# A decoder layer on one core: the scan's decays move from PSUM to SBUF, a bank joins the planner

## Chip, core and metric

One Trainium2 chip, one core. The metric is the device time of one execution in microseconds. One core runs five engines with queues of their own: TensorE (PE, matmuls), VectorE (DVE), ScalarE (ACT), GpSimd (POOL) and SyncE (SP, which here issues DMAs). They meet only through semaphores.

## What is computed

A decoder layer on x (4 batches x 512 tokens x 512) in three residual parts: latent attention, a selective state-space block driven by a second input, and a mixture of experts.

```
x = x + attention(layernorm(x))            # latent, rope, causal, 64 wide
x = x + ssm(ctx, layernorm(x))             # gate z = layernorm(x)
x = x + moe(layernorm(x))                  # 32 experts, top 4, plus a shared expert

# ssm, per batch: 512 channels, 16 states each, 512 time steps
u  = silu(conv4(in_proj(ctx)) + conv_b)
dt, B, C = softplus(dt_proj(...)), x_proj rows
state[t] = state[t-1] * exp(dt[t] * A) + dt[t] * u[t] * B[t]
y[t]     = sum over the 16 states of state[t] * C[t]
out      = (y + D * u) * silu(z)
```

## The kernel before

The work comes in three stages: a prologue that prepares batch 0, a scan stage, and an expert stage (its own block, with its own PSUM banks) behind a barrier.

**The scan stage** runs 4 phases (batches) of 64 steps. A step k is one (channel group of 128, state) pair: time lies along the free axis, so one instruction scans 128 channels x 512 time steps. Per step:
- ScalarE writes the decay exp(dt * A) (L788), one step ahead (AHEAD_ACT = 1), into one of two PSUM banks, `decay_ps = banks[0:2]` (L312). It waits until scan k - 2 is done (N_DA = 2).
- POOL multiplies `dtu` by the broadcast B (L597), two steps ahead, into `scan_in`, a ring of three in SBUF. It waits until scan k - 3 is done.
- VectorE runs the scan (L1119, `tensor_tensor_scan`) from `decay_ps` and `scan_in` into `state` (SBUF), and `times_c` (L1107), which multiplies the state by the C row that PE broadcast into PSUM (`cb_ps`, banks 2 and 3, L1309).
- PE sums the 16 products of a channel group with an identity matmul into `y_ps`, bank 4 (L1317).

**Side work.** All other work of the layer for the neighbouring batches is laid between these steps by a planner that runs when the kernel is built (`_plan`, L94). It places chains of tasks on (engine, step) slots by costs (ROOM per engine and step), lags between engines and wished steps. A chain that starts on PE needs a PSUM bank from `GENERAL = (5, 6, 7)` for some steps; if none is free the chain is moved on by a step, and among free ones the bank that was idle longest is taken. Each engine emits its tasks in the order of the plan, and PE waits for the reader of a bank's previous user. The plan is one period of 64 steps, the same for each batch.

Tasks that the prediction speaks of:
- `conv` (L826, VectorE, three per channel group), `conv_tanh` (L674, ScalarE, into the SBUF tile `cth`), `u_gate` (L831, VectorE, from `cth` and `u`).
- softplus of dt: `e_rest` (L538) and `log1p` (L543) on POOL, `dt` (L863) on VectorE.
- `qk_rolled` (read at L922), `attn_out` (read at L950), `earlier` (read at L1059), `y_T` (read at L972), `ffn_gate_lo`, the first half of a shared-expert matmul.
- `scatter` (L580): POOL writes the descriptors of 16 indirect DMAs per batch that store the normed rows for the experts.

**Once**, at step 16 of the prologue phase, PE folds two weight products into banks 0 and 2 and ScalarE copies them out (L625; matmuls at L1144).

In the routing (`route`), `kept2` is written and read in tasks 7 and 8, `prod` from task 16 on.

Of the kernel before, what the change touches and what calls it, by code (L numbers as in the profile page):

```python
# [17 lines left out]
ACT = mybir.ActivationFunctionType  # L18
# [5 lines left out]
P = 128  # L24
B, T, D = 4, 512, 512
TT = T // P
KD = D // P
DC, DCTX, NS, RK = 64, 256, 16, 16
DI = 512
CH = DI // P  # L30
E, TOPK, G, CAP = 32, 4, 4, 128
# [12 lines left out]
N_DA, N_CB, N_DBU, N_H, N_HC, N_DT = 2, 2, 3, 2, 3, 7  # L44
# [33 lines left out]
ROOM = {"pe": 2.6, "act": 2.6, "dve": 1.3, "pool": 1.5}  # L78
LAG = {"dve": {"dve": 0.5, "act": 1, "pool": 1, "pe": 1}, "act": {"dve": 1, "act": 0, "pool": 1, "pe": 1},
       "pool": {"dve": 0.5, "act": 0.5, "pool": 0, "pe": 1}, "pe": {"dve": 1, "act": 1, "pool": 1, "pe": 0}}  # L80
GENERAL = (5, 6, 7)


FIRST_GATE, ATTENTION = 4, -64
# [191 lines left out]
def decoder_layer(nc, x, ctx_t, lat_w, comp_w, qk_w, in_w, xp_w, dtp_w, chan, gate_w, token_b,  # L276
                  shared_w, expert_w, const_f, const_b, out, rows_dram):
    stack = ExitStack()
    with stack:
# [20 lines left out]
        folded = sem("folded")  # L300
# [6 lines left out]
        with ExitStack() as first:  # L307
            def sb(name, shape, dt=F32):
                return first.enter_context(nc.sbuf_tensor(name, shape, dt))

            banks = [first.enter_context(nc.psum_tensor(f"bank{i}", [P, 512], F32)) for i in range(8)]
            decay_ps, cb_ps, y_ps = banks[0:2], banks[2:4], banks[4]  # L312


            cmp_w = sb("cmp_w", [P, 2 * DC + 2])
# [50 lines left out]
            dt_of = lambda b, c: dt_ring[:, (b * CH + c) % N_DT, :]  # L366

            upad = sb("upad", [P, T + 3])
            cth = sb("cth", [P, T])
            xd = sb("xd", [DC, T])  # L370
            bc_parts = sb("bc_parts", [96, 2, T], BF16)

# [27 lines left out]
            score = sb("score", [P, TT, E])  # L400
            score_b = sb("score_b", [P, TT, E])
            kept = sb("kept", [P, TT, E])
            kept2 = sb("kept2", [P, TT, E])
            m8 = sb("m8", [P, TT * G, 8])
            gs8 = sb("gs8", [P, TT, 8])
            g8 = sb("g8", [P, TT, 8])
# [4 lines left out]
            eif = sb("eif", [P, TT * TOPK])  # L411
            hot = sb("hot", [P, TT * TOPK, E])
            prod = sb("prod", [P, TT * TOPK, E])
            chosen = sb("chosen", [P, TT, E], BF16)
            seen = sb("seen", [P, E], BF16)
            wraw = sb("wraw", [P, TT * TOPK])
# [187 lines left out]
            def _(act):  # L604
# [17 lines left out]
                def fold():  # L622
                    act.wait_ge(weights_in, 16 * 6)
                    act.wait_ge(weff_psum, 1)
                    nc.scalar.copy(weff[:, :, :], banks[0][:, 0:KD * DC].rearrange("p (k c) -> p k c", c=DC)).then_inc(folded, 1)  # L625
                    act.wait_ge(weff_psum, 2)
                    nc.scalar.copy(wout[:, :], banks[2][0:DC, :]).then_inc(folded, 1)

                    act.wait_ge(folded, 2)
# [147 lines left out]
                for phase in range(-1, B + 2):  # L777
                    for step in range(STEPS):
                        if (phase, step) == FOLD_AT:
                            fold()  # L780
                        k = phase * STEPS + step + AHEAD_ACT
                        if 0 <= k < NK:
                            b, c, n = k // STEPS, k % STEPS // NS, k % NS
                            if k >= N_DA:
                                act.wait_ge(S["scan"], k - N_DA + 1)
                            if n == 0:
                                act.wait_ge(*done("dt", b, c))
                            nc.scalar.activation(decay_ps[k % N_DA][:, :], dt_of(b, c), ACT.Exp,  # L788
                                                 scale=a_neg[:, c, n:n + 1]).then_inc(S["decay"], 1)
                        for task, b, i in side_work("act", phase, step):  # L790
                            tasks[task](b, i)

            @block.vector
            def _(dve):
# [314 lines left out]
                for phase in range(-1, B + 2):  # L1109
                    for step in range(STEPS):  # L1110
                        if (phase, step) == FOLD_AT:
                            fold()
                        k = phase * STEPS + step
                        if 0 <= phase < B:
                            dve.wait_ge(S["decay"], k + 1)
                            dve.wait_ge(S["scan_in"], k + 1)
                            if k >= N_H:
                                dve.wait_ge(S["times_c"], k - N_H + 1)
                            V.tensor_tensor_scan(state[:, k % N_H, :], decay_ps[k % N_DA][:, :], scan_in[:, k % N_DBU, :],  # L1119
                                                 0.0, ALU.mult, ALU.add).then_inc(S["scan"], 1)  # L1120
                        for task, b, i in side_work("dve", phase, step):
                            tasks[task](b, i)
                        if 0 <= k - 1 < NK:
                            times_c(k - 1)
                        for task, b, i in side_work("dve", phase, step + 0.5):
                            tasks[task](b, i)

            @block.tensor
            def _(pe):
# [10 lines left out]
                def fold():  # L1140

                    pe.wait_ge(weights_in, 16 * 6)
                    for k in range(KD):
                        last = MM(banks[0][:, k * DC:(k + 1) * DC], lat[:, k * P:(k + 1) * P], cmp_w[:, 0:DC], start=True, stop=True)  # L1144
                    last.then_inc(weff_psum, 1)
                    pe.wait_ge(lat_summed, 1)
                    MM(banks[2][0:DC, :], cmp_w[:, DC:2 * DC], lat[:, D:2 * D], start=True, stop=True).then_inc(weff_psum, 1)
# [456 lines left out]
```

## Time and profile before

| | us |
|---|---|
| median of 3 runs (lowest, highest) | 1271.46 (1268.99, 1272.13) |
| profiled execution, its own time | 1271.19 |
| its span | 1269.3 |
| busy: PE, VectorE, ScalarE, POOL | 978.3, 845.0, 421.4, 568.5 |
| prologue, scan stage, its tail, expert stage | 99.7, 828.3, 79.0, 262.3 |

The stage limits are the first scan's start (99.7), the last scan's end (928.0) and the expert stage's first load of weights (about 1007). In the rows below an instruction is named by engine, line, operation and tiles (output<-inputs); `bank` is a PSUM bank, all other tiles named here are in SBUF. A row of the timeline has start and duration in us; brackets hold the idle time before it and what ended it.

### The profile page before, as it was taken

The page shows a single profiled execution, that of the slowest core. Times are in us where ns is not written, and L with a number is a line of the kernel's source. Part 1 is how long each engine was busy: PE and PEld are TensorE (multiplying, and loading weights), DVE is VectorE, ACT ScalarE, POOL GpSimd, SP SyncE. Part 2 cuts the span into 40 slices and gives each one's busy share as a digit, 9 for nine tenths or more (in the row PEclk, how much of TensorE's full clock was granted, in tenths as well). Part 3 has the DMA queues.
Part 4 walks back from the last instruction along what each step waited for, and adds up shares of the span by engine and source line. Part 5 has one row for each costly group of instructions (what it writes and reads, how often), then busy time and mean ns, then how long its engine had stood idle before and what let it go on. Part 6 is the DMA issues. An engine that isn't in the chain of part 4 may idle for free. (4 is left out here: it accounts for less than half of the span.)

```text
span 1269.3 us, 10671 instructions
## 1 busy us (share of the span) xinstructions
PE 978.3 (77%) x2682; PEld 429.6 (34%) x2682; DVE 845.0 (67%) x1497; ACT 421.4 (33%) x725; POOL 568.5 (45%) x514
## 2 busy tenths in 40 slices
PE   3479677778798796779889667979759598888882
PEld 1143222333342342234234323434244243443341
DVE  4427888868899887889988788989845122222221
ACT  3435335434443433444443344323220021111110
POOL 0433457655354586444468754437711311221112
PEclk8557777868897997889799899989879898898897
DMA  3270001100020121002001200011101499898873
GB/s 113 86 262 1 17 0 30 38 0 1 1 67 17 57 88 56 1 1 67 17 17 69 80 1 1 17 34 46 44 0 52 150 337 316 265 324 266 264 215 42
DMA packets 35700, 109.74 MB, mean 86 GB/s; under 512 B 7200, under 2 KB 7904, under 8 KB 31552
## 3 DMA queue, kind: packets, MB, share of 16 engines
q1 hardware_dynamic: 25920, 97.79, 21.2%
q0 software_dynamic: 9728, 11.37, 5.3%
q8 instruction: 19, 0.31, 0.1%
q14 instruction: 33, 0.27, 0.1%
HBM read 84.67 MB, written 38.80 MB: 97 GB/s over the span
## 5 line engine op out<-in xcount | busy, mean ns | idle before, releaser
L597 POOL TENSOR_TENSOR scan_in<-dtu,b_all 128x512 f32<-128x512 f32 x256 | 344.7, 1347 | 336.9 <-DVE state L1119 334.9
L1119 DVE TENSOR_TENSOR_SCAN state<-bank,scan_in 128x512 f32<-128x512 f32 x256 | 311.8, 1218 | 25.2 <-ACT bank L788 8.0
L1317 PE MATMUL bank<-state_c,cf 128*128 128x512 f32 x512 | 312.5, 696 | 4.7 <-DVE ybuf L960 3.7
L1309 PE MATMUL bank<-bc_parts,cb 96*128 96x512 bf16 x256 | 111.6, 437 | 157.5 <-DVE state_c L1107 156.7
L788 ACT ACTIVATE bank<-dt_ring,a_neg 128x512 f32<-128x512 f32 x256 | 174.9, 689 | 167.7 <-DVE state L1119 167.6
L1107 DVE TENSOR_TENSOR state_c<-state,bank 128x512 f32<-128x512 f32 x256 | 171.6, 671 | 0.7 <-PE bank L1309 0.4
L1525 POOL DMA_INDIRECT out<-ex_out,ex_token x32 | 49.4, 1545 | 214.5 <-DVE ex_out L1512 170.6
L1422 PE MATMUL ex_bank<-ex_w,ex_rowsT 128*128 128x512 f32 x256 | 130.5, 636 | 3.4 <-DMA ex_w<-expert_w 2.7
L1309 PEld LDWEIGHTS bank<-bc_parts,cb 96*128 96x128 bf16 x256 | 25.8, 101 | 310.5 <-DVE state_c L1107 287.5
L1279 PE MATMUL bank<-xT,shw 128*128 128x512 f32 x256 | 125.7, 623 | 1.1 <-DVE turn_c L1088 0.8
L1317 PEld LDWEIGHTS bank<-state_c,cf 128*128 128x128 f32 x512 | 112.6, 223 | 38.1 <-issue 25.2
L1512 DVE COPY ex_out<-ex_bank 128x512 f32<-128x512 f32 x32 | 22.1, 692 | 154.6 <-DMA out<-ex_out,ex_token 150.5
L580 POOL DMA_INDIRECT rows_dram<-rowx,slot_i x64 | 66.5, 1039 | 54.3 <-DVE slot_i L1074 39.9
L1279 PEld LDWEIGHTS bank<-xT,shw 128*128 128x128 f32 x256 | 51.3, 204 | 69.6 <-issue 67.7
L1422 PEld LDWEIGHTS ex_bank<-ex_w,ex_rowsT 128*128 128x128 f32 x256 | 49.4, 204 | 53.3 <-issue 50.3
L702 ACT COPY b_all<-bank 128x512 f32<-128x512 f32 x64 | 36.6, 589 | 76.1 <-PE bank L1172 76.0
L1447 PE MATMUL ex_bank<-ex_w,ex_hT 128*128 128x512 f32 x128 | 60.8, 597 | 0.5 <-ACT ex_hT L1476 0.5
L1292 PE MATMUL bank<-shw,turn_c 128*128 128x512 f32 x128 | 59.3, 593 | 2.2 <-DMA shw<-shared_w 1.3
L1476 ACT COPY ex_hT<-ex_bank 128x256 f32<-128x256 f32 x32 | 11.9, 373 | 132.6 <-PE ex_bank L1437 132.6
L826 DVE SCALAR_TENSOR_TENSOR u<-upad,chn_w,u 128x512 f32<-128x512 f32 x48 | 42.1, 878 | 17.1 <-ACT u L648 16.8
L1154 PE MATMUL bank<-xr,inw 128*128 128x512 f32 x64 | 36.3, 706 | 7.2 <-DMA cb<-const_b 7.2
L1437 PE MATMUL ex_bank<-ex_cid,ex_h 128*128 128x128 f32 x64 | 14.0, 304 | 33.0 <-DVE ex_h L1504 33.0
(170 smaller groups left out, 1158.8 us busy)
## 6 DMA issues: line engine op xcount, KB each, us to landing
ex_w<-expert_w SPq DMA_DIRECT2D x32, 1536.0 KB, 8.7
shw<-shared_w SPq DMA_DIRECT2D x24, 512.0 KB, 4.0
rows_dram<-rowx SPq DMA_DIRECT2D x1, 8448.0 KB, 28.4
ex_rows<-rows_dram SPq DMA_DIRECT2D x32, 264.0 KB, 4.5
xr<-x_in SPq DMA_DIRECT2D x16, 256.0 KB, 2.7
base<-x_in SPq DMA_DIRECT2D x4, 1024.0 KB, 5.7
out<-base SPq DMA_DIRECT2D x16, 256.0 KB
xr<-ctx_t SPq DMA_DIRECT2D x4, 512.0 KB, 5.7
```

Of the source, the lines that this page charges most:

```text
L580: nc.gpsimd.indirect_dma_start(out=rows_dram, out_offset=bass.IndirectOffsetOnAxis(ap=slot_i[:, j:j + 1], axis=0), in_=rowx[:, j // TOPK, ...
L597: nc.gpsimd.tensor_tensor(scan_in[:, k % N_DBU, :], dtu[:, c, :], b_all[:, n, :], ALU.mult).then_inc(S["scan_in"], 1)
L788: nc.scalar.activation(decay_ps[k % N_DA][:, :], dt_of(b, c), ACT.Exp, scale=a_neg[:, c, n:n + 1]).then_inc(S["decay"], 1)
L1107: V.tensor_tensor(state_c[:, k % N_HC, :], state[:, k % N_H, :], cb_ps[k % N_CB][:, :], ALU.mult).then_inc(S["times_c"], 1)
L1119: V.tensor_tensor_scan(state[:, k % N_H, :], decay_ps[k % N_DA][:, :], scan_in[:, k % N_DBU, :], 0.0, ALU.mult, ALU.add).then_inc(S["scan" ...
L1279: last = MM(ps[:, :], shw[:, f % 2, which, k * P:(k + 1) * P], xT[:, k, :], start=(k == 0), stop=(k == KD - 1))
L1292: last = MM(ps[:, :], hT[:, f, t * P:(t + 1) * P], sh_down[:, f * D:(f + 1) * D], start=(f == 0), stop=(f == KF - 1))
L1309: MM(cb_ps[k % N_CB][:, :], pick[:, NS + n:NS + n + 1].to_broadcast([96, P]), bc_parts[:, b % 2, :], start=True, stop=True).then_inc(S["c_ ...
L1317: MM(y_ps[:, :], ident, state_c[:, k % N_HC, :], start=(n == 0), stop=(n == NS - 1)).then_inc(S["state_sum"], 1)
L1422: last = MM(hid_ps[j % N_X][:, :], rowsT[:, j % N_X, k * P:(k + 1) * P], wts[:, j, k * F2:(k + 1) * F2], start=(k == 0), stop=(k == KD - 1))
L1447: last = MM(down_ps[j % N_X][:, :], hT[:, j % N_X, k * P:(k + 1) * P], wts[:, j, KD * F2 + k * D:KD * F2 + (k + 1) * D], start=(k == 0), s ...
L1525: nc.gpsimd.indirect_dma_start(out=out, out_offset=bass.IndirectOffsetOnAxis(ap=tok[:, j:j + 1], axis=0), in_=ob[:, j % N_X, :], in_offset ...
```

## The change

The decays go to a new SBUF tile `decay` of two buffers. Of the two PSUM banks that this frees, bank 1 joins the planner's general banks (four instead of three), and bank 0 becomes `cth`, the output of `conv_tanh`, whose SBUF tile goes away. The folded weights pass through bank 3 instead of bank 0. `kept2` becomes a part of `prod`, which saves SBUF. No wait, no count of instructions and no size changes; the planner, with a fourth bank to give, may lay its chains in another order.

```diff
-GENERAL = (5, 6, 7)
+GENERAL = (1, 5, 6, 7)
...
-            decay_ps, cb_ps, y_ps = banks[0:2], banks[2:4], banks[4]
+            cth, cb_ps, y_ps = banks[0], banks[2:4], banks[4]
...
-            cth = sb("cth", [P, T])
+            decay = sb("decay", [P, N_DA, T])
...
-            kept2 = sb("kept2", [P, TT, E])
...
             prod = sb("prod", [P, TT * TOPK, E])
+            kept2 = prod[:, 0:TT, :]
...
-                    nc.scalar.copy(weff[:, :, :], banks[0][:, 0:KD * DC].rearrange("p (k c) -> p k c", c=DC)).then_inc(folded, 1)
+                    nc.scalar.copy(weff[:, :, :], banks[3][:, 0:KD * DC].rearrange("p (k c) -> p k c", c=DC)).then_inc(folded, 1)
...
-                            nc.scalar.activation(decay_ps[k % N_DA][:, :], dt_of(b, c), ACT.Exp,
+                            nc.scalar.activation(decay[:, k % N_DA, :], dt_of(b, c), ACT.Exp,
                                                  scale=a_neg[:, c, n:n + 1]).then_inc(S["decay"], 1)
...
-                            V.tensor_tensor_scan(state[:, k % N_H, :], decay_ps[k % N_DA][:, :], scan_in[:, k % N_DBU, :],
+                            V.tensor_tensor_scan(state[:, k % N_H, :], decay[:, k % N_DA, :], scan_in[:, k % N_DBU, :],
                                                  0.0, ALU.mult, ALU.add).then_inc(S["scan"], 1)
...
-                        last = MM(banks[0][:, k * DC:(k + 1) * DC], lat[:, k * P:(k + 1) * P], cmp_w[:, 0:DC], start=True, stop=True)
+                        last = MM(banks[3][:, k * DC:(k + 1) * DC], lat[:, k * P:(k + 1) * P], cmp_w[:, 0:DC], start=True, stop=True)
```

## Rows read from the trace of the kernel before

**Rows 1.** Windows by stage: us; busy PE, PEld, DVE, ACT, POOL; clock; DMA.
```profile
99.70:928.00 828.30, 666.45 (x1814) 279.06 (x1814) 718.80 (x1139) 332.03 (x555) 472.79 (x419) 0.87 0.09 29
1007.00:1269.30 262.30, 201.93 (x576) 96.10 (x576) 60.82 (x192) 42.86 (x96) 49.45 (x32) 0.88 0.80 257
```

**Rows 2.** Page, costliest groups: busy us, mean ns; idle before, releaser.
```profile
L597 POOL TENSOR_TENSOR scan_in<-dtu,b_all 128x512 f32<-128x512 f32 x256 | 344.7, 1347 | 336.9 <-DVE state L1119 334.9
```

**Rows 3.** Timeline, VectorE, POOL and ScalarE in dense steps, first and last.
```profile
113.12 1.27 POOL L597 TENSOR_TENSOR scan_in<-dtu,b_all 128x512 f32<-128x512 f32 x1 [0.97 <-DVE state L1119]
113.75 1.22 DVE L1119 TENSOR_TENSOR_SCAN state<-bank,scan_in 128x512 f32<-128x512 f32 x1
...
920.98 1.22 DVE L1119 TENSOR_TENSOR_SCAN state<-bank,scan_in 128x512 f32<-128x512 f32 x1
...
922.12 0.66 DVE L1107 TENSOR_TENSOR state_c<-state,bank 128x512 f32<-128x512 f32 x1
922.23 0.69 ACT L788 ACTIVATE bank<-dt_ring,a_neg 128x512 f32<-128x512 f32 x1 [1.24 <-DVE state L1119]
922.28 1.27 POOL L597 TENSOR_TENSOR scan_in<-dtu,b_all 128x512 f32<-128x512 f32 x1 [0.67 <-DVE state L1119]
...
922.91 1.22 DVE L1119 TENSOR_TENSOR_SCAN state<-bank,scan_in 128x512 f32<-128x512 f32 x1
```

**Rows 4.** Lines L1119 and L1079: count, duration min/median/max in ns.
```profile
L1119 DVE TENSOR_TENSOR_SCAN state<-bank,scan_in x256: 1197/1223/1226, 99.7 to 926.8; 128x512 f32<-128x512 f32 x128
...
L1079 DVE SCALAR_TENSOR_TENSOR fth<-fth,bank x16: 660/682/689, 367.1 to 980.0; 128x512 f32<-128x512 f32 x16
```

**Rows 5.** Timeline, a product between two VectorE operations with two SBUF operands.
```profile
331.21 0.67 DVE L831 SCALAR_TENSOR_TENSOR u<-cth,u 128x512 f32<-128x512 f32 x1
331.37 1.63 POOL L597 TENSOR_TENSOR scan_in<-dtu,b_all 128x512 f32<-128x512 f32 x1 [0.93 <-DVE state L1119]
331.79 1.75 DVE L826 SCALAR_TENSOR_TENSOR u<-upad,chn_w,u 128x512 f32<-128x512 f32 x1
```

**Rows 6.** Timeline, first scan that starts while another product runs.
```profile
100.96 1.26 POOL L597 TENSOR_TENSOR scan_in<-dtu,b_all 128x512 f32<-128x512 f32 x1 [14.11 <-DVE state L1119]
...
101.97 1.21 DVE L1119 TENSOR_TENSOR_SCAN state<-bank,scan_in 128x512 f32<-128x512 f32 x1
```

**Rows 7.** Timeline, scans beside `e_rest` and `log1p` of POOL.
```profile
632.72 1.27 POOL L538 TENSOR_TENSOR turn_b<-turn_a,turn_b 128x512 f32<-128x512 f32 x1 [0.36 <-DVE turn_b L859]
633.37 1.22 DVE L1119 TENSOR_TENSOR_SCAN state<-bank,scan_in 128x512 f32<-128x512 f32 x1
...
662.90 1.72 POOL L543 TENSOR_TENSOR turn_b<-turn_a,turn_b 128x512 f32<-128x512 f32 x1
663.41 1.21 DVE L1119 TENSOR_TENSOR_SCAN state<-bank,scan_in 128x512 f32<-128x512 f32 x1
```

**Rows 8.** Timeline, descriptors of two scatters beside VectorE's work.
```profile
440.79 1.50 POOL L580 DMA_INDIRECT rows_dram<-rowx,slot_i  x1 [0.19 <-issue]
441.08 0.68 DVE L863 SCALAR_TENSOR_TENSOR dt_ring<-dt_ring,turn_b 128x512 f32<-128x512 f32 x1
441.68 1.21 DVE L1119 TENSOR_TENSOR_SCAN state<-bank,scan_in 128x512 f32<-128x512 f32 x1
...
444.42 1.02 POOL L580 DMA_INDIRECT rows_dram<-rowx,slot_i  x1 [0.16 <-issue]
```

**Rows 9.** Groups by line, ScalarE, an SBUF-to-SBUF form with two pointer operands.
```profile
L638 ACT ACTIVATE gx<-base,nb,rs 128x512 f32<-128x512 f32 x16 | 12.0, 800 | 0.0
```

**Rows 10.** Waits of VectorE, scan stage: us in total, times, longest.
```profile
DVE base L972 <- PE bank L1176: 12.5, 9, 2.2
...
DVE turn_a L922 <- PE bank L1208: 7.9, 3, 3.6
...
DVE ybuf L960 <- PE bank L1317: 0.5, 1, 0.5
```

**Rows 11.** Timeline, PE at the half clock, two `state_sum` passes.
```profile
399.92 0.61 PE L1309 MATMUL bank<-bc_parts,cb 96*128 96x512 bf16 x1 [0.64 <-DVE state_c L1107]
...
400.32 1.92 PE L1317 MATMUL bank<-state_c,cf 128*128 128x512 f32 x2
```

## The prediction

> **What bounds the kernel now.** I read the busy time by stage first. The scan stage, 828.3 us of the 1269.3 us span, has VectorE busy for 718.8 us of it, PE for 666.5 and POOL for 472.8; the expert stage that follows takes 262.3 us and holds nothing that the change touches [rows 1]. The chain of waits only reaches back into the expert stage, so it says nothing about the scans, and the rest of the reading is the timeline of the scan stage. Then the groups: POOL makes 256 products `scan_in` (L597), 344.7 us, and nearly all its idle time before them ends with a scan [rows 2]. Then one dense stretch, where a step has no side work: scan, `times_c`, scan, at 1.93 us per step (920.98 to 922.91). The reader is to see in it that POOL starts its next product 0.08 us after a scan ends and takes 1.27 us, so that it ends 0.64 us into the next scan. The two engines overlap in every such step [rows 3]. VectorE is the bound of this stage, and the overlap with POOL is what keeps its steps that short.
>
> **The scan's new operands.** Now the scan reads one operand from PSUM (decay) and one from SBUF (`scan_in`). After the change it reads both from SBUF, as POOL's product does. What the trace shows of such pairs:
> - With at most one SBUF operand VectorE doesn't notice POOL: the 256 scans last 1197 to 1226 ns whatever POOL does, and the 16 `fth<-fth,bank` operations 660 to 689 ns [rows 4].
> - With two SBUF operands the one that comes second is held until the first is through. `u_gate` (L831) has both in SBUF, starts 0.16 us before a product and takes its usual 0.67 us; the product then lasts 1.63 us instead of 1.27. The next `conv` (L826) starts while this product runs and lasts 1.75 us; it ends at 333.54, 0.54 us after the product (333.00) [rows 5].
>
> The Trainium skill, "SBUF — State Buffer", section "Who interferes with whom", states the same as a rule: a VectorE instruction with two SBUF inputs contends with a GpSimd instruction that reads SBUF, and the loser blocks fully. By that rule, the trace agrees.
>
> So I expect a scan that meets a running product to wait for its end. How much of the scan's 1.22 us is left then? `u_gate` needs 0.67 us alone and the held `conv` 0.54 us after its release, so some 0.12 us of the fixed part passes under the wait. A held scan then ends 1.10 us after the product. The skill's words, that the loser blocks fully, could be read as the whole 1.22 us after the release; that would add 0.12 us for each of the 82 scans counted below, 10 us in all, and the row of the `conv` speaks against it.
>
> **Part 1, scans held by products and by POOL's other full-width work.** I went through all 256 scans of the timeline and took, where a 128x512 TENSOR_TENSOR of POOL was running at the scan's start, its end minus the scan's start minus 0.12 us. The 44 scans that follow a step with a scatter are kept for part 2. In the rest:
> - 42 scans meet a product with 0.60 to 0.66 us to go, from 113.75 to 922.91; each is held 0.515 us: 21.7 us [rows 3].
> - 28 scans meet a product at another point, the first at 101.97 with 0.25 us to go (held 0.13), the rest up to 0.74 us: 8.5 us in sum [rows 6].
> - 5 scans meet an `e_rest` (L538), as at 633.37, held 0.50 us: 2.5 us. 7 meet a `log1p` (L543), as at 663.41 where it has 1.21 us to go, held 1.08 us: 7.6 us [rows 7].
>
> Sum: 82 scans, 40.3 us. The geometry repeats after the change, because POOL's product starts from the end of the scan before it, late or not: a dense step becomes 1.10 + 0.08 + 1.27 = 2.45 us instead of 1.93.
>
> **Part 2, steps with a scatter.** `rows_dram` descriptors (L580) take 1.02 us beside a scan as it is now. Beside a two-SBUF operation they are stopped as well: the one that starts at 440.79 takes 1.50 us and ends 0.54 us after the `dt` (L863) that ran from 441.08 to 441.76 [rows 8]. With a two-SBUF scan I take it that the descriptor work, issued as the scan begins, is stopped until the scan's end, needs 0.54 us more, and only then comes the product. Such a step can't be shorter than 1.10 + 0.54 + 0.05 + 1.27 = 2.96 us. Over the 44 steps, from the scan at 441.68 on, what is missing to 2.96 us is 17.0 us in sum; with the bound of a dense step, 2.45 us, it is 5.7 us. The row of the stopped scatter is nearest, so 17.0.
>
> **Part 3, what the change gives back.** `u_gate` now reads `cth` from PSUM and no longer stops the product; in 6 places a held `conv` follows directly and ends 0.36 us earlier [rows 5]: -2.2 us. ScalarE writes the decay to SBUF: 0.69 us each, after which it idles 1.24 us in a dense step [rows 3]. Its slowest SBUF-to-SBUF form of this size, with two pointer operands, takes 0.80 us [rows 9], so the price is between 0 and 0.11 us, under that idle time: nothing. If that cover were gone it would be 28 us over 256. The Trainium skill, "ScalarE: Activation LUTs", section "Step-by-step: what each stage is for", says that ScalarE writes to PSUM faster than to SBUF, which points the same way as that bound and changes no term. The fold in bank 3 runs once, before the first `c_bcast` needs the bank; `kept2` over `prod` adds no wait, since `prod` is written only nine routing steps later.
>
> **Part 4, the fourth general bank.** Worked through by its own rules, the planner of before moves 9 of its 72 bank chains on for want of a bank, 11 steps in all (two `ffn_gate_lo`, `attn_out`, `qk_rolled`, `earlier` and others). Those can go back, and which engine step they fall on changes. The total work stays. The waits of VectorE that such chains could shorten are, for example, 7.9 us on `qk_rolled` (L922) [rows 10]; I bound the effect by 5 us either way and take zero.
>
> **Part 5, what absorbs.** The parts 1 to 3 make 40.3 + 17.0 - 2.2 = 55.1 us. VectorE's waits for PE in the scan stage, eight groups from L972 with 12.5 us down to L960 with 0.5 us, make 43.2 us [rows 10]. Where PE is behind on its own work, a held scan is paid from such a wait. Most follow work that itself hangs on the scan, so I take a fifth, 8 us; the bounds are 0 and 25. Net +47 us.
>
> **The time.** The profiled execution took 1271.2 us with a span of 1269.3 us, and the median of the three runs is 1271.5: 1271.2 + 47 = 1318 us.
>
> **The rivals.**
> - *The scan isn't held.* The rows that show the holding are scalar_tensor_tensor and tensor_tensor forms; a scan takes 1.22 us for 512 elements where those take 0.67, and may leave room on the port or read its operands in another way. Then POOL costs nothing, 2.2 us come back from `u_gate` and up to 5 us from the bank: 1264 to 1273 us, likeliest 1267, faster. It decides from the point where the held time per scan falls under 0.02 us. Against it: every two-SBUF operation of the trace that meets a running product is held. Chance 0.12, split evenly between faster and within 0.3%.
> - *VectorE's waits swallow more.* Scatters hold as little as in the lower bound (5.7) and 20 us are absorbed: 40.3 + 5.7 - 2.2 - 20 = 24, so 1295 us. For it: VectorE idles 109.5 us in this stage (828.3 - 718.8). Chance 0.18.
> - *PE loses its clock.* PE idles more in a dense step, and at the half clock (1.2 GHz) two `state_sum` matmuls take 1.92 us [rows 11], with a `c_bcast` of 0.61 beside them 2.53 us, more than the 2.45 us of the held step. In 86 dense or scatter steps that is 0.08 us each, 7 us, plus what the shared expert's matmuls lose. With nothing absorbed: 1271 + 55 + 7 + 10 = 1343 us. Chance 0.15.
> - *Forecast.* As worked out above, 1295 to 1343 around 1318. Chance 0.55.
>
> **The numbers.** 1318 us is the likeliest. The range 1289 to 1344 leaves out the rival without holding (0.12) and some 0.08 on both sides. Faster by over 0.3% (about what a measurement can tell from no change): 0.06; within 0.3%: 0.06; slower: 0.88.
>
> **What would show it.** In the changed kernel the scans should no longer all last 1.2 us: those that start during a product should read 1.6 to 1.8 us, their ends 1.10 us behind the product's, and no scan should run through a product's end. A dense step should read 2.45 us. The scan group's busy time should rise by some 40 us plus part of the scatter term; POOL's products that start behind an already running scan should be longer than 1.27 us. Stages before and behind the scans should stay within a few microseconds. If the scans still read 1.22 us beside products, the first rival holds; if they are held but the stage grows by under 30 us, part 5 was too small; if PE's granted clock falls below the 0.87 of before in the scan stage [rows 1], it is the third.

## The result and the profile after

| | median, us | runs, us | profiled execution, us | its span | granted clock |
|---|---|---|---|---|---|
| before | 1270.4 | 1262.3 to 1278.1 (10) | 1271.2 | 1269.3 | 0.85 |
| after | 1316.5 | 1304.7 to 1323.7 (10) | 1321.8 | 1320.0 | 0.84 |

The changed kernel is slower: ratio 1.0362, 95% interval 1.0323 to 1.0401, 46.1 us by the medians. Forecast were 1318 us and a range from 1289 to 1344.

The windows by stage of the changed kernel (length; busy time and instructions of PE, PEld, DVE, ACT, POOL; granted clock; DMA share; GB/s): all before the scan stage, the scan stage (from 105.7 to 982.0; the window is set 0.2 us late), and from where the experts run.

```profile
0.00:105.90 105.90, 51.28 (x132) 25.29 (x133) 39.71 (x73) 40.70 (x68) 28.63 (x43) 0.63 0.39 138
105.90:982.20 876.30, 684.55 (x1809) 282.40 (x1807) 787.05 (x1133) 337.36 (x548) 533.04 (x419) 0.84 0.08 28
...
1061.00:1320.00 259.00, 201.31 (x575) 94.31 (x573) 60.16 (x189) 42.91 (x96) 49.45 (x32) 0.92 0.79 257
```

Beside [rows 1]: the scan stage went from 828.3 to 876.3 us and VectorE's busy time in it from 718.8 to 787.1. The first scan starts 6.0 us later (99.7 to 105.7), and what lies behind the last scan became 3.3 us shorter (341.3 to 338.0 us). So the 50.7 us by which the span grew are 6.0 + 48.0 - 3.3. The profiled execution is among the slower ones of the changed kernel, 5.3 us above its median, which is why its span grew by more than the 46.1 us.

The costliest groups on the page of the changed kernel (busy us, mean ns; idle before, releaser):

```profile
L597 POOL TENSOR_TENSOR scan_in<-dtu,b_all 128x512 f32<-128x512 f32 x256 | 359.5, 1408 | 324.4 <-DVE state L1119 323.0
L1119 DVE TENSOR_TENSOR_SCAN state<-decay,scan_in 128x512 f32<-128x512 f32 x256 | 383.7, 1499 | 20.9 <-ACT decay L788 3.3
...
L788 ACT ACTIVATE decay<-dt_ring,a_neg 128x512 f32<-128x512 f32 x256 | 183.1, 720 | 219.3 <-DVE state L1119 219.2
...
L580 POOL DMA_INDIRECT rows_dram<-rowx,slot_i x64 | 93.9, 1466 | 49.0 <-DVE slot_i L1074 36.5
```

The scans took 311.8 us before and take 383.7, the products 344.7 [rows 2] and now 359.5. By line L1119 the scans last 1183 ns at least, 1226 in the median and 3122 at most, where the highest before was 1226 [rows 4]: 120 of them last over 1300 ns. The 64 scatters went from 66.5 to 93.9 us.

The end of the scan stage in the timeline of the changed kernel (start us, us, engine, line; in brackets the idle time before), which answers to [rows 3]:

```profile
970.86 1.27 POOL L597 TENSOR_TENSOR scan_in<-dtu,b_all 128x512 f32<-128x512 f32 x1 [1.16 <-DVE state L1119]
971.49 1.72 DVE L1119 TENSOR_TENSOR_SCAN state<-decay,scan_in 128x512 f32<-128x512 f32 x1
973.13 0.66 DVE L1107 TENSOR_TENSOR state_c<-state,bank 128x512 f32<-128x512 f32 x1
...
973.29 1.27 POOL L597 TENSOR_TENSOR scan_in<-dtu,b_all 128x512 f32<-128x512 f32 x1 [1.16 <-DVE state L1119]
973.92 1.72 DVE L1119 TENSOR_TENSOR_SCAN state<-decay,scan_in 128x512 f32<-128x512 f32 x1
```

The scan at 971.49 meets a product that ends at 972.13 and itself ends at 973.21, 1.08 us later; from scan to scan the step is 2.43 us where it was 1.93. POOL starts its next product 0.08 us after the scan, as before. This is the picture that was forecast (1.10 and 2.45 us).

The long dense stretch looks different. The same view of VectorE and POOL:

```profile
251.26 4.34 POOL L597 TENSOR_TENSOR scan_in<-dtu,b_all 128x512 f32<-128x512 f32 x2
...
253.09 1.44 DVE L1119 TENSOR_TENSOR_SCAN state<-decay,scan_in 128x512 f32<-128x512 f32 x1
253.42 4.33 POOL L597 TENSOR_TENSOR scan_in<-dtu,b_all 128x512 f32<-128x512 f32 x2
...
254.46 0.66 DVE L1107 TENSOR_TENSOR state_c<-state,bank 128x512 f32<-128x512 f32 x1
255.25 1.44 DVE L1119 TENSOR_TENSOR_SCAN state<-decay,scan_in 128x512 f32<-128x512 f32 x1
```

(A row with x2 holds two products that follow each other at once.) Here the scan at 253.09 waits for the end of the product before it, lasts 1.44 us and ends at 254.53. The next product starts 0.33 us into this scan and waits for its end in turn: two such products fill 4.33 us, 2.17 us each where one alone takes 1.27. Each engine is released by the other, and the step is 2.15 us (253.09 to 255.25). Of the changed kernel's steps 16 lie between 2.39 and 2.45 us, and only 8 are left at 1.93, where 58 were.

The waits of VectorE in the scan stage of the changed kernel (total us, times, longest), for [rows 10]:

```profile
DVE bank L931 <- PE bank L1219: 19.3, 13, 2.6
DVE base L950 <- PE bank L1237: 16.5, 6, 4.5
...
DVE base L972 <- PE bank L1176: 4.5, 6, 1.5
...
DVE turn_a L922 <- PE bank L1208: 2.8, 3, 1.3
```

The waits of before on L972 and L922 (12.5 and 7.9 us) went down to 4.5 and 2.8; L931 and L950 have 35.8 us now, where they had 12.1. In all VectorE idles 89.3 us in this stage (876.3 - 787.1) after 109.5.

### The profile page after: what moved, and what is told of

Same layout as the page of the kernel before. It is cut to its first block and busy times, and to the rows that moved or that the text cites. A ratio compares the mean times of both kernels' runs of the same rounds, so it can differ in the third digit from the quotient of the medians.

```text
span 1320.0 us, 10670 instructions
## 1 busy us (share of the span) xinstructions
PE 993.2 (75%) x2682; PEld 430.9 (33%) x2682; DVE 914.0 (69%) x1497; ACT 428.7 (32%) x725; POOL 628.5 (48%) x514
## 5 line engine op out<-in xcount | busy, mean ns | idle before, releaser
L597 POOL TENSOR_TENSOR scan_in<-dtu,b_all 128x512 f32<-128x512 f32 x256 | 359.5, 1408 | 324.4 <-DVE state L1119 323.0
L1119 DVE TENSOR_TENSOR_SCAN state<-decay,scan_in 128x512 f32<-128x512 f32 x256 | 383.7, 1499 | 20.9 <-ACT decay L788 3.3
L1317 PE MATMUL bank<-state_c,cf 128*128 128x512 f32 x512 | 325.1, 722 | 3.5 <-DVE ybuf L960 2.2
L1309 PE MATMUL bank<-bc_parts,cb 96*128 96x512 bf16 x256 | 115.5, 452 | 187.5 <-DVE state_c L1107 186.1
L788 ACT ACTIVATE decay<-dt_ring,a_neg 128x512 f32<-128x512 f32 x256 | 183.1, 720 | 219.3 <-DVE state L1119 219.2
L1107 DVE TENSOR_TENSOR state_c<-state,bank 128x512 f32<-128x512 f32 x256 | 170.9, 668 | 0.3 <-issue 0.2
L1317 PEld LDWEIGHTS bank<-state_c,cf 128*128 128x128 f32 x512 | 117.5, 232 | 34.1 <-issue 20.9
L580 POOL DMA_INDIRECT rows_dram<-rowx,slot_i x64 | 93.9, 1466 | 49.0 <-DVE slot_i L1074 36.5
L1292 PE MATMUL bank<-shw,turn_c 128*128 128x512 f32 x128 | 62.7, 622 | 2.0 <-DMA shw<-shared_w 1.1
L826 DVE SCALAR_TENSOR_TENSOR u<-upad,chn_w,u 128x512 f32<-128x512 f32 x48 | 40.3, 839 | 13.0 <-ACT u L648 12.7
```

Of the source, the lines that this page charges most:

```text
L580: nc.gpsimd.indirect_dma_start(out=rows_dram, out_offset=bass.IndirectOffsetOnAxis(ap=slot_i[:, j:j + 1], axis=0), in_=rowx[:, j // TOPK, ...
L597: nc.gpsimd.tensor_tensor(scan_in[:, k % N_DBU, :], dtu[:, c, :], b_all[:, n, :], ALU.mult).then_inc(S["scan_in"], 1)
L788: nc.scalar.activation(decay[:, k % N_DA, :], dt_of(b, c), ACT.Exp, scale=a_neg[:, c, n:n + 1]).then_inc(S["decay"], 1)
L1107: V.tensor_tensor(state_c[:, k % N_HC, :], state[:, k % N_H, :], cb_ps[k % N_CB][:, :], ALU.mult).then_inc(S["times_c"], 1)
L1119: V.tensor_tensor_scan(state[:, k % N_H, :], decay[:, k % N_DA, :], scan_in[:, k % N_DBU, :], 0.0, ALU.mult, ALU.add).then_inc(S["scan"], 1)
L1292: last = MM(ps[:, :], hT[:, f, t * P:(t + 1) * P], sh_down[:, f * D:(f + 1) * D], start=(f == 0), stop=(f == KF - 1))
```

## The experiments

Theory A is the forecast: a scan with two SBUF operands is held until POOL's product is through, and that alone makes the kernel slower. The rivals: B, it is the planner's order with four banks; C, the scan is slower from SBUF whatever POOL does; D, the scatters carry most of it. The median and the ratio to the kernel before are over all executions, the last three columns are of the profiled one; "held" is the sum of what scans last over 1218 ns each. The profiled execution of noscatter_before took 9.9 us more than its median, that of pool_write 8.0 more and that of one_cb 7.5 less, so small differences between stages say nothing.

| kernel | median, us | ratio (95%) | scan stage, us | held, us | scans over 1300 ns |
|---|---|---|---|---|---|
| three_banks | 1328.2 | 1.0442 (1.0394 to 1.0491) | 892.3 | 75.6 | 124 |
| mixed_3banks | 1300.6 | 1.0235 (1.0187 to 1.0283) | 860.7 | 39.8 | 62 |
| pool_write | 1247.2 | 0.9811 (0.9766 to 0.9857) | 801.7 | 23.5 | 25 |
| one_psum_decay | 1261.5 | 0.9921 (0.9886 to 0.9956) | 818.7 | 0 | 0 |
| noscatter_before | 1262.5 | 0.9963 (0.9938 to 0.9987) | 831.8 | 0 | 0 |
| noscatter_after | 1288.3 | 1.0149 (1.0086 to 1.0212) | 848.1 | 55.4 | 122 |
| one_decay_3banks | 1277.5 | 1.0056 (1.0023 to 1.0090) | 836.4 | 0 | 0 |
| one_cb | 1263.5 | 0.9928 (0.9898 to 0.9959) | 810.6 | 0 | 0 |
| halves | 1316.0 | 1.0363 (1.0295 to 1.0431) | 867.8 | 50.8 | 101 |
| five_banks | 1257.8 | 0.9916 (0.9881 to 0.9950) | 813.9 | 0 | 0 |

**three_banks**: the changed kernel with the planner's banks, and so its order, of before.

```diff
-GENERAL = (1, 5, 6, 7)
+GENERAL = (5, 6, 7)
```

> The changed kernel with the planner's general banks set back to three (bank 1 stays unused); decays in SBUF and cth in PSUM as in the change. The order of all instructions is then that of before. Theory 1 (POOL's reads hold the two-SBUF scan, the bank is neutral): 1311 to 1322 us, scan group still about 384 us busy, scans up to 2.3 us long and longer beside scatters; the first scan starts near 99.7 us again instead of 105.9. Rival (the new order of the work costs the time): 1270 to 1285 us although the scans are held.

1328.2 us, 58.0 above the 1270.2 of the kernel before beside it and above the 1311 to 1322 that a bank without effect would give. Its window of the scan stage (98.1 to 990.5, the window 0.3 us late), with the columns of the first one above, and two groups of its page:

```profile
98.40:990.70 892.30, 693.38 (x1814) 287.86 (x1812) 791.75 (x1138) 337.72 (x555) 524.51 (x419) 0.84 0.08 27
```

```profile
L1119 DVE TENSOR_TENSOR_SCAN state<-decay,scan_in 128x512 f32<-128x512 f32 x256 | 386.7, 1511 | 17.9 <-issue 0.7
...
L580 POOL DMA_INDIRECT rows_dram<-rowx,slot_i x64 | 96.4, 1506 | 53.0 <-DVE slot_i L1074 39.5
```

The order is that of before, so this is the kernel on which the forecast's terms can be read one by one. The stage grew by 64.0 us, VectorE's busy time by 73.0, its idle time fell from 109.5 to 100.6. B falls: the order of four banks takes 11.7 us off the damage and causes none of it.

**mixed_3banks**: that kernel again, but the even decays go to PSUM and only the odd ones to SBUF.

```diff
-            decay = sb("decay", [P, N_DA, T])
+            cth = sb("cth", [P, T])
+            decay_sb = sb("decay_sb", [P, T])
+            decay = (banks[0], decay_sb)
...
```

> Order of before (three general banks), cth in SBUF; of the two decay buffers one lies in a PSUM bank (even steps) and one in SBUF (odd steps). Theory 1: only odd scans are held, even ones read 1.20 to 1.23 us although they meet running products as often; about half of the cost, 1288 to 1300 us. Rival (something common to the changed kernel slows VectorE, such as ScalarE's slower decay or the new order): even and odd scans alike, time near 1270 or near 1316.

1300.6 us. The groups of the page by form:

```profile
L1121 DVE TENSOR_TENSOR_SCAN state<-decay_sb,scan_in 128x512 f32<-128x512 f32 x128 | 195.0, 1523 | 11.2 <-ACT decay_sb L790 1.7
L1121 DVE TENSOR_TENSOR_SCAN state<-bank,scan_in 128x512 f32<-128x512 f32 x128 | 155.7, 1217 | 7.9 <-ACT bank L790 0.2
```

Line L1121 in duration of the scans (count, min/median/max in ns):

```profile
L1121 DVE TENSOR_TENSOR_SCAN state<-bank,scan_in x128: 1198/1223/1225, 99.3 to 956.8; 128x512 f32<-128x512 f32 x128
L1121 DVE TENSOR_TENSOR_SCAN state<-decay_sb,scan_in x128: 1198/1225/2779, 101.6 to 958.7; 128x512 f32<-128x512 f32 x128
```

In one execution, beside the same POOL, none of the scans from PSUM lasts over 1225 ns, and 62 of those from SBUF last over 1300. C falls with the same execution: the 44 SBUF scans that meet no instruction of POOL last 1198 to 1226 ns, as those from PSUM do. Half the held time (39.8 of 75.6 us) goes with about half the loss (30.4 of 58.0 us).

**pool_write**: POOL's product becomes a memset of equal length, which writes SBUF and reads nothing. The scans get no fresh products.

```diff
-                            nc.gpsimd.tensor_tensor(scan_in[:, k % N_DBU, :], dtu[:, c, :], b_all[:, n, :],
-                                                    ALU.mult).then_inc(S["scan_in"], 1)
+                            if k:
+                                pool.wait_ge(S["scan_in"], k)
+                            nc.gpsimd.memset(spin, 0.0).then_inc(S["scan_in"], 1)
...
```

The parts left out fill `scan_in` with zeros once and give the memset rows of `b_all` into which ScalarE then no longer copies.

> The changed kernel, but POOL's product is left out: in its place a memset of 1408 elements, about as long (1.27 us), that reads nothing (the scans run on zeros). Theory 1 in its narrow form (what holds is a read of SBUF by POOL): scans beside it 1.22 us again, only those beside e_rest, log1p and the bias addition held, about 15 us of holding left beside scatter effects; 1265 to 1290 us. If any access of POOL holds the scan: scans 1.7 us as in the changed kernel and 1305 to 1320 us. If the scan from two SBUF operands or the slower decay is the cost by itself: 1305 to 1320 us with evenly long scans.

1247.2 us, less than the 1265 to 1290 that were expected. The timeline of this kernel, first beside a memset (L601), then beside a `log1p` (L545), then beside the descriptors of a scatter (L582):

```profile
111.73 1.27 POOL L601 MEMSET b_all<- 128x1408 f32 x1 [1.48 <-DVE state L1122]
112.45 1.23 DVE L1122 TENSOR_TENSOR_SCAN state<-decay,scan_in 128x512 f32<-128x512 f32 x1
...
433.41 1.62 POOL L545 TENSOR_TENSOR turn_b<-turn_a,turn_b 128x512 f32<-128x512 f32 x1
433.83 2.28 DVE L1122 TENSOR_TENSOR_SCAN state<-decay,scan_in 128x512 f32<-128x512 f32 x1
...
473.66 1.13 POOL L582 DMA_INDIRECT rows_dram<-rowx,slot_i  x1 [0.20 <-issue]
...
474.40 1.77 DVE L1122 TENSOR_TENSOR_SCAN state<-decay,scan_in 128x512 f32<-128x512 f32 x1
```

The scan at 112.45 runs through the end of the memset (113.00) in its usual 1.23 us; 61 scans that meet a memset and no other work of POOL last 1.20 to 1.23 us. The one at 433.83 meets an operation that reads, is held, and ends 1.08 us after it (435.03 to 436.11). All 25 scans over 1300 ns stand beside such a POOL operation or beside descriptors, none beside a memset alone. So it is the reading by POOL that holds a scan, not POOL being busy. The Trainium skill, "SBUF — State Buffer", section "Who interferes with whom", says that a GpSimd instruction that only writes SBUF doesn't contend with a VectorE instruction with two SBUF inputs; these rows agree. The kernel is faster than before for other reasons too: `conv` and `u_gate`, which have two SBUF operands in every version, aren't held by a memset either (`conv` took 42.1 us before and 35.5 here), and the planner has its fourth bank.

**one_psum_decay**: the decay back in PSUM but in one bank only; the other freed bank goes to the planner as in the changed kernel.

```diff
-N_DA, N_CB, N_DBU, N_H, N_HC, N_DT = 2, 2, 3, 2, 3, 7
+N_DA, N_CB, N_DBU, N_H, N_HC, N_DT = 1, 2, 3, 2, 3, 7
...
-            cth, cb_ps, y_ps = banks[0], banks[2:4], banks[4]
+            decay_ps, cb_ps, y_ps = banks[0], banks[2:4], banks[4]
...
-            decay = sb("decay", [P, N_DA, T])
+            cth = sb("cth", [P, T])
```

> A way to the fourth general bank without the SBUF operand: one decay buffer, in PSUM bank 0 (N_DA = 1), cth in SBUF, bank 1 general, order of the change. No scan is held (1.22 us each). The decay of step k+1 can start only when scan k has ended: 0.08 + 0.69 us, against 0.71 us to the next scan in a dense step, so about 0.1 us in each of some 65 dense steps and more where ScalarE is busy: 7 to 20 us. Theory 1 with a neutral bank: 1277 to 1292 us. If the fourth bank is worth something by itself: 1265 to 1275 us.

1261.5 us, 0.8% under the kernel before, and under both expectations. Its page:

```profile
L1119 DVE TENSOR_TENSOR_SCAN state<-bank,scan_in 128x512 f32<-128x512 f32 x256 | 311.5, 1217 | 25.6 <-ACT bank L788 14.7
```

No scan is held. The price of the single buffer is the 14.7 us, in 53 waits, in which the scan waits for the decay that ScalarE may only write once the scan before it is through: a dense step is 1.98 us. So the gain from the freed bank can be had without paying for it in the scan.

**noscatter_before** and **noscatter_after**: both kernels without the 64 scatters, so that the experts' rows aren't written.

```diff
-                    nc.gpsimd.indirect_dma_start(
-                        out=rows_dram, out_offset=bass.IndirectOffsetOnAxis(ap=slot_i[:, j:j + 1], axis=0),
...
+                    if j == TT * TOPK - 1:
+                        nc.gpsimd.memset(tick[:, :], 0.0).then_inc(scattered, 1)
```

> The kernel before with the 64 scatters of the normed rows left out (in the place of the 16 of a batch a one-element memset on POOL gives the signal; the expert stage then works on empty rows). It gives the scan stage of before without scatters, as the base for its pair. All theories: scan stage 815 to 828 us, since the scatters hardly touch VectorE here; the tail shortens by up to 5 us.

> The changed kernel with the same 64 scatters left out. Theory 1 as sized in the prediction (scatters make 17 of 57 us of holding): the held time of the scans falls from 73 us to 45 to 55. Theory 1b (descriptor work itself holds the scan and lets the next product ahead of it, which is what the scans of 2.5 us beside scatters look like): it falls to about 40 us, no scan over 2.35 us is left beside products, and the scan stage shrinks by 15 to 30 us against the changed kernel, much more than in the pair before. Rival (scatters only coincide with dense steps): both members of the pair shrink alike.

1262.5 and 1288.3 us. Without scatters the change costs 25.8 us, with them (1316.5 against 1269.3 beside these runs) 47.2: the scatters carry 21.4 us of it. D is right for just under half. The held time falls from 72.7 to 55.4 us, near the 45 to 55 of the forecast's own size and not to the 40 of descriptor work that holds by itself, and as many scans are held (122 after 120), but the longest lasts 2.31 us instead of 3.12. That a step that loses its scatter becomes a dense one, whose scan then meets a product, fits this and wasn't tried by itself. The scan stage of noscatter_before, 831.8 us, lies above the 815 to 828 expected, in the slowest of its executions. The granted clock of the scan stage is 0.87 in both kernels of this pair: 25.8 us of the loss are there without any change of the clock.

**one_decay_3banks**: one_psum_decay with the planner's three banks, to measure the bank and the single buffer apart.

```diff
-GENERAL = (1, 5, 6, 7)
+GENERAL = (5, 6, 7)
```

> One decay buffer in PSUM, cth in SBUF, three general banks, so the order of before; bank 1 unused. It prices the single decay buffer alone: 0.1 us in each of some 65 dense steps and more where ScalarE is busy, 5 to 15 us slower than before, 1275 to 1285 us. Theory 2 (the fourth general bank is worth about 12 us whatever happens to the scans) then gives 1261 + 12 or more; if the bank is worth something only where scans are held, this kernel reads about 1262 like the one with four banks.

1277.5 us, against 1269.3 of before: the single decay buffer costs some 8 us by the medians (ratio 1.0056). Against one_psum_decay the fourth bank brings 16.0 us; with held scans it brought 11.7. So it doesn't depend on the holding.

**one_cb**: the kernel before with the two banks of `c_bcast` made one, and the freed one given to the planner.

```diff
-N_DA, N_CB, N_DBU, N_H, N_HC, N_DT = 2, 2, 3, 2, 3, 7
+N_DA, N_CB, N_DBU, N_H, N_HC, N_DT = 2, 1, 3, 2, 3, 7
...
-GENERAL = (5, 6, 7)
+GENERAL = (3, 5, 6, 7)
...
-            decay_ps, cb_ps, y_ps = banks[0:2], banks[2:4], banks[4]
+            decay_ps, cb_ps, y_ps = banks[0:2], banks[2:3], banks[4]
...
-                        if k == 0:
-                            c_bcast(0)
                         if 0 <= k < NK:
-                            if k + 1 < NK:
-                                c_bcast(k + 1)
+                            c_bcast(k)
```

> The kernel before with the fourth general bank taken elsewhere: one bank for the broadcast C row instead of two (its matmul is issued one step later, behind the same times_c that PE waits for anyway), bank 3 general, both decay buffers in PSUM. No scan is held and no decay waits for its scan. In a dense step the C row then comes 0.4 to 0.6 us after times_c, 1.26 us before it is needed, so it costs nothing there; where PE has long side work it may be late. Theory 2: 1250 to 1262 us. If the late C row costs more than the bank brings: over 1270.

1263.5 us, the same as one_psum_decay within the runs' spread: the fourth bank can be had from either pair. What the single C bank costs by itself no run shows.

**halves**: the changed kernel with each product as two instructions of 256 elements.

```diff
-                            nc.gpsimd.tensor_tensor(scan_in[:, k % N_DBU, :], dtu[:, c, :], b_all[:, n, :],
+                            nc.gpsimd.tensor_tensor(scan_in[:, k % N_DBU, 0:T // 2], dtu[:, c, 0:T // 2], b_all[:, n, 0:T // 2],
+                                                    ALU.mult)
+                            nc.gpsimd.tensor_tensor(scan_in[:, k % N_DBU, T // 2:T], dtu[:, c, T // 2:T], b_all[:, n, T // 2:T],
                                                     ALU.mult).then_inc(S["scan_in"], 1)
```

> The changed kernel with POOL's product made by two instructions of 256 columns instead of one of 512. Theory 1 with a hold per instruction: a scan that starts 0.63 us behind the product's start waits only for the half that runs, which ends some 0.7 us after the start, so dense holds shrink from 0.2 to 0.5 us to under 0.15 us and the second half waits for the scan's end instead; scan group busy time falls from 384 us to 340 to 365, total 1295 to 1312 us, less gain if POOL's longer work (about 0.2 us more per product) comes late. Rival (the hold ends only when POOL's queue of products is empty, or bandwidth is shared): no shorter scans, 1316 to 1335 us.

1316.0 us: no change, where 4 to 21 us were looked for. The page:

```profile
L1121 DVE TENSOR_TENSOR_SCAN state<-decay,scan_in 128x512 f32<-128x512 f32 x256 | 361.8, 1413 | 49.3 <-POOL scan_in L599 34.0
L597 POOL TENSOR_TENSOR scan_in<-dtu,b_all 128x256 f32<-128x256 f32 x256 | 226.9, 887 | 240.5 <-DVE state L1121 239.0
L599 POOL TENSOR_TENSOR scan_in<-dtu,b_all 128x256 f32<-128x256 f32 x256 | 226.7, 885 | 0.0
```

Does the hold go by POOL's instruction or by the whole product? 44 scans start while a first half runs. 20 of them, with 0.28 us of it or more to go, end 1.08 to 1.09 us after this half, and the second half waits. 5 with 0.10 us to go aren't held at all. But 19 that start in its last 0.05 us wait for the second half too. So the hold goes by the instruction, and two instructions in a row can still hold a scan together.

The scans' busy time fell by 21.9 us, and not where it was to fall: in the steps without a scatter the scans are held for 47.6 us (39.1 in the changed kernel), in those with one for 3.2 (33.6). There the descriptors and two halves follow each other so late that VectorE stands still before the scan instead of in it: 32.1 of the 34.0 us that it waits for the product. What the scans give back is spent in another wait. The products themselves went from 359.5 to 453.6 us.

**five_banks**: one decay bank, one `c_bcast` bank, five for the planner.

```diff
-N_DA, N_CB, N_DBU, N_H, N_HC, N_DT = 2, 2, 3, 2, 3, 7
+N_DA, N_CB, N_DBU, N_H, N_HC, N_DT = 1, 1, 3, 2, 3, 7
...
-GENERAL = (5, 6, 7)
+GENERAL = (1, 3, 5, 6, 7)
...
-            decay_ps, cb_ps, y_ps = banks[0:2], banks[2:4], banks[4]
+            decay_ps, cb_ps, y_ps = banks[0], banks[2:3], banks[4]
...
```

> Both ways of freeing a bank together, nothing in SBUF: one decay buffer in bank 0, one C row in bank 2, five general banks (1, 3, 5, 6, 7), cth in SBUF. The single decay buffer costs 7 us (1277.5 against 1270.2 with the order of before), the late C row nothing known. If a fifth bank brings as much as the fourth: 1245 to 1257 us. If four banks were enough for the planner: 1260 to 1270 us.

1257.8 us, the lowest of the kernels that compute everything; 3.7 us under one_psum_decay, whose runs overlap with these (1250.5 to 1265.2 against 1256.5 to 1266.4). The fifth bank together with the single C bank adds little; the two aren't taken apart. This version is 11.7 us under the kernel before and 58.7 under the changed one.

## Why the prediction came out as it did

The total is within 2 us of the forecast, and that is luck: the scatter steps cost more than they were given, and the bank, which was given nothing, took as much back. Taken apart on three_banks, which has the order of before:

- **The new operands, and part 1: right.** Only scans with two SBUF operands are held, only beside POOL's reading, and they end 1.08 to 1.10 us after what held them. In that kernel 71 scans are held by products for 29.4 us (forecast 70 scans, 30.2), beside `e_rest` for 1.9 (2.5), 7 beside `log1p` for 7.5 (7.6), and 0.5 more beside an operation that I hadn't counted (the bias addition, L572): 39.3 us for 40.3.
- **Part 2, the scatters: the size was off.** The failing step is "what is missing to 2.96 us", 17.0 us. That was a length of steps, and in three_banks the same 44 steps are 24.0 us longer than before. Inside its scatter steps 40 scans are held for 36.0 us, of which waits that get shorter take a part back. The forecast took a scatter step as POOL's chain and let VectorE's side work run under it. The timeline of the changed kernel says otherwise:

```profile
470.94 1.82 POOL L580 DMA_INDIRECT rows_dram<-rowx,slot_i  x1 [0.17 <-issue]
...
472.56 2.60 DVE L1119 TENSOR_TENSOR_SCAN state<-decay,scan_in 128x512 f32<-128x512 f32 x1
472.80 1.28 POOL L597 TENSOR_TENSOR scan_in<-dtu,b_all 128x512 f32<-128x512 f32 x1
...
475.09 0.66 DVE L1092 TENSOR_TENSOR base<-base,bank 128x512 f32<-128x512 f32 x1
475.67 0.67 DVE L1107 TENSOR_TENSOR state_c<-state,bank 128x512 f32<-128x512 f32 x1
...
476.48 1.91 DVE L1119 TENSOR_TENSOR_SCAN state<-decay,scan_in 128x512 f32<-128x512 f32 x1
...
477.46 1.74 POOL L580 DMA_INDIRECT rows_dram<-rowx,slot_i  x1 [0.17 <-issue]
...
479.10 2.50 DVE L1119 TENSOR_TENSOR_SCAN state<-decay,scan_in 128x512 f32<-128x512 f32 x1
```

  The wait is inside the scan, and the side work (`base`, L1092) stands behind it on the same engine, so this step is 3.92 us (472.56 to 476.48) and not 2.96. The step behind it has no such work and takes 2.62 us (476.48 to 479.10), so the bound of 2.96 doesn't hold for the single step either; the two take 6.54 us where the bound gives 5.92. Besides, the descriptor work ends 0.81 us after the scan that stopped it (478.39 to 479.20) where 0.54 was taken [rows 8]. And a third thing was not thought of at all: the scan at 472.56 is already waiting for descriptor work, and the next product, which starts 0.24 us after it, gets ahead of it; the scan ends 1.08 us after that product. Of the 40 held scans in the scatter steps of three_banks, 38 end so behind a product and two behind the bias addition.
- **Part 3: right in size.** ScalarE takes 720 ns for a decay in SBUF and 689 in PSUM (both forms in mixed_3banks), within 0 to 0.11 us, and nobody waits for it: VectorE's wait on L788 is 3.3 us in total. VectorE's busy time outside the scans fell by 1.9 us (73.0 - 74.9), for which 2.2 were forecast.
- **Part 5, what absorbs: the size came out, the way did not.** VectorE's idle time in the stage fell by 9.0 us (8 forecast). But it was to come from the waits for PE, and these rose from 43.6 to 45.1 us. What fell are the waits for ScalarE, from 45.9 to 30.6 us; those for POOL rose from 1.7 to 5.4. Some of the lines, first of the kernel before, then of three_banks:

```profile
DVE u L826 <- ACT u L648: 10.6, 4, 3.1
DVE state L1119 <- ACT bank L788: 8.0, 4, 2.3
DVE bank L931 <- PE bank L1219: 7.4, 13, 0.8
...
DVE bank L931 <- PE bank L1219: 13.5, 12, 2.7
...
DVE u L826 <- ACT u L648: 7.2, 4, 2.6
...
DVE state L1119 <- ACT decay L788: 0.2, 1, 0.2
```

  The terms add up to 39.3 + 36.0 - 1.9 - 9.0 = 64.4 us, and the stage grew by 64.0. This only keeps the books, since busy and idle time together are the stage; it doesn't prove a single term. The forecast was 47 for it; by the medians of the whole kernel it is 58.0.
- **Part 4, the fourth bank: wrong, outside its bound.** "I bound the effect by 5 us either way and take zero" counted 9 chains that could move back and one wait of 7.9 us. It brings 11.7 us with held scans and 16.0 without. Only the chains that were moved on for want of a bank were counted. But every chain that hangs on one of them can come earlier too: between the plans of the two kernels 145 of 334 tasks change their step, 128 of them to an earlier one, by up to 5 steps (`g_norm`). In the waits: from three_banks to the changed kernel the scan stage is 16.0 us shorter and VectorE's idle time in it falls by some 11 us (100.6 to 89.3), again from the waits for ScalarE (30.6 to 16.7), while those for PE stay (45.1 and 45.3). L859 goes from 12.7 to 4.6, L972 from 9.4 to 4.5, L987 from 5.7 to 0.9, although L950 goes up from 3.8 to 16.5. The stage ahead takes 7.6 us of it back, as below. Which of the moved chains does which of this wasn't tried.
- **The dense step: 2.45 us only where POOL starts right behind the scan.** In the long dense stretch it is 2.15 us, since there the product waits for the scan as much as the scan for the product, and both have their fixed parts pass under the wait. That the geometry repeats was right for 16 steps only.
- **What was to be seen:** the scan group was to rise by some 40 us and part of the scatter term, and rose by 71.9. The stage ahead was to stay within a few microseconds; the first scan comes 6.0 us later, and it is the planner's fourth bank that does this: every kernel here with three general banks has 67 VectorE instructions ahead of the first scan, which starts at 98.1 to 100.0, every one with four has 72 and starts it at 105.7 to 107.7.
- **The rivals:** no holding is refuted by 120 held scans. More swallowed is refuted by the 9.0 us. The clock did fall in the scan stage, 0.87 to 0.84, and in three_banks too, which was to be the sign of the third rival. Its way isn't seen: in front of `times_c` (L1107) VectorE waited 0.4 us for PE in the kernel before and not at all in the changed one, and the dense step reads 2.43 us, not 2.53. Nor can the clock be the whole: the pair without scatters loses 25.8 us at an equal 0.87. But a share of it isn't excluded. Among the changed kernel's executions those with the lower granted clock are the slower ones (1304.7 us at 0.852, 1323.7 at 0.835), and no run keeps the clock and the scatters apart.

So 46.1 us measured are 58.0 for the decays in SBUF in the old order, of which the scatters carry more than they were given, less 11.7 for a bank that was given nothing.

## What to carry to other kernels

Before an operand of a VectorE instruction moves from PSUM to SBUF, count the instructions beside it on POOL that read SBUF, descriptor work included. VectorE and GpSimd then meet not only through semaphores: with two SBUF operands each meeting costs what is left of POOL's instruction less some 0.12 us, and a wait that lies inside an instruction pushes back all side work queued behind it on its engine. A PSUM bank freed for the matmuls of side work was worth 12 to 16 us here, and the two kernels that free it by halving a pair of PSUM buffers are 8.7 and 5.8 us under the kernel before; so shorten a pair of buffers and leave the operand in PSUM, rather than move it. Where a change does two things, forecast and run them apart: here the sum looked right while its terms were off.

## What the runs showed of the hardware that was not expected

- Descriptor work is stopped by a two-SBUF scan: a piece takes 1.04 us in the mean in the kernel before, 1.47 in the changed one, and 1.74 us in the median there. The Trainium skill, "SBUF — State Buffer", section "Who interferes with whom", infers that descriptor generation needs the write interface of the shared port pair, while a `tensor_tensor` takes only the read interface; the rows differ, and here the measurement decides. These are indirect descriptors, and their instruction also reads `slot_i` from SBUF; which access is stopped isn't shown.
- It can also hold such a scan, but seldom does by itself. In pool_write 30 scans start while a descriptor record runs, and 28 of them take their usual 1.2 us. The other two, the one at 474.40 among them, last some 1.8 us and end 1.38 us after the record (474.79 to 476.17), 0.3 us more than behind a product, so this work reaches beyond its record.
- Behind descriptor work a product can pass a scan that already waits: the one at 472.80 passes the scan of 472.56, and in three_banks two pass scans that began 0.58 us before them. That is no general rule. In the long dense stretch the product at 253.42 doesn't pass the scan that has waited since 253.09 for the product before it, and in halves four scans behind descriptors go ahead of products that start 0.18 to 0.23 us after them. What decides wasn't found.
- A waiting product also has part of its fixed time behind it when it is released: the scan at 253.09 ends at 254.53, the next one at 256.69, so by 1.08 us for its own rest the product between them ended at 255.61, 1.08 us after its release instead of 1.27. Two engines that stop each other in turn so run at 2.15 us per step, less than 2.43.
- Two products of 256 elements take 1.77 us together in the mean (887 + 885 ns) where one of 512 takes 1.41, waits for the scan included in both.
